# One gate chain for all four sequences in place of one for each half

**Profiler page.** The page is one execution under the profiler, slowest core; times in us unless marked ns, Lnnn a source line. Parts: engine busy times, 40 slices in busy tenths (PEclk is TensorE's granted clock), DMA queues, the critical chain, the costliest instruction groups (busy, mean ns, idle before and its releaser), DMA issues.

```text
span 280.3 us, 4934 instructions
## 1 busy us (share of the span) xinstructions
PE 229.7 (82%) x1540; PEld 195.2 (70%) x1540; DVE 173.6 (62%) x497; ACT 105.5 (38%) x285; POOL 126.6 (45%) x129
## 2 busy tenths in 40 slices
PE   1998876665996996996685575899999999999990
PEld 1897746443874665675484474899999999999980
DVE  3584837499979889999998620334534445445330
ACT  1347469645375685769433540001001010010110
POOL 6220043121375454524788271236455465564642
PEclk9999996895999799799996569689999999999996
DMA  7950198399988676142821055347788798991010
GB/s 207 347 145 13 33 322 289 104 326 233 325 270 273 219 241 198 37 116 57 298 80 39 6 199 149 78 133 241 247 295 251 288 323 273 318 391 31 21 27 17
DMA packets 37674, 52.30 MB, mean 187 GB/s; under 512 B 6387, under 2 KB 22266, under 8 KB 37648
## 3 DMA queue, kind: packets, MB, share of 16 engines
q1 hardware_dynamic: 35344, 47.86, 54.8%
q0 software_dynamic: 2304, 4.12, 4.3%
HBM read 40.92 MB, written 9.58 MB: 180 GB/s over the span
## 4 chain that ended last, share of the span: by engine, by line
PE 50%; DVE 20%; DMA 8%; POOL 7%; issue 6%; ACT 5%; SPq 3%; POOLq 1%; DVEq 0%; ACTq 0%
PE pq L839 23%; PE pq L847 10%; DMA decay<-mrows 4%; POOL small L414 4%; PE pq L691 3%; PE pown L635 3%; PE pown L722 3%; ACT decay L520 2%; POOL xbuf L406 2%; DVE rowsX L1105 2%; PE pq L676 1%; DVE st L1109 1%; DMA rowsX<-in_x_dram 1%; DVE decay L1012 1%; DVE hs L1101 1%
## 5 line engine op out<-in xcount | busy, mean ns | idle before, releaser
L839 PE MATMUL pq<-qkT,W 128*128 128x96 f32 x512 | 68.8, 290 | 0.0
L839 PEld LDWEIGHTS pq<-qkT,W 128*128 128x128 f32 x512 | 66.9, 206 | 0.1
L453 POOL DMA_INDIRECT out_dram<-qkT x32 | 29.1, 911 | 46.9 <-DVE qkT L1250 46.6
L622 ACT ACTIVATE qkT<-pq 128x160 f32<-128x160 f32 x32 | 9.7, 304 | 95.1 <-PE pq L839 95.1
L1241 DVE TENSOR_TENSOR qkT<-pq,qkT 128x160 f32<-128x160 f32 x32 | 10.4, 324 | 47.9 <-ACT qkT L622 47.9
L520 ACT ACTIVATE decay<-decay,tok 128x128 f32<-128x128 f32 x128 | 39.0, 387 | 1.4 <-POOL decay L390 1.4
L390 POOL TENSOR_SCALAR_AFFINE_SELECT decay<-decay 128x1024 f32<-128x1024 f32 x16 | 18.7, 1168 | 41.9 <-DMA decay<-mrows 41.7
L691 PE MATMUL pq<-qm,qkT 128*128 128x512 f32 x64 | 36.2, 695 | 0.0
L722 PE MATMUL pown<-ve,decay 128*128 128x96 f32 x256 | 32.5, 283 | 2.1 <-DVE hs L1033 2.1
L722 PEld LDWEIGHTS pown<-ve,decay 128*128 128x128 f32 x256 | 31.5, 201 | 2.3 <-issue 2.3
L847 PE MATMUL pq<-W,qkT 128*80 128x256 f32 x128 | 33.0, 381 | 0.0
(11 more groups left out here) (141 smaller groups left out, 361.3 us busy)
## 6 DMA issues: line engine op xcount, KB each, us to landing
decay<-mrows SPq DMA_DIRECT2D x16, 512.0 KB, 6.0
W<-in_L_ffn_w_gate_dram SPq DMA_DIRECT2D x32, 256.0 KB, 4.1
W<-in_L_ffn_w_up_dram SPq DMA_DIRECT2D x32, 256.0 KB, 4.4
W<-in_L_ffn_w_down_dram SPq DMA_DIRECT2D x32, 256.0 KB, 5.0
xbuf<-xinit SPq DMA_DIRECT2D x1, 2600.0 KB, 14.6
qkT<-xbuf SPq DMA_DIRECT2D x8, 325.0 KB, 3.7
qm<-qkT SPq DMA_DIRECT2D x64, 32.0 KB, 3.0
out_dram<-base SPq DMA_DIRECT2D x16, 128.0 KB, 2.1
```

The lines of the kernel that those rows point to most:

```text
L453: nc.gpsimd.indirect_dma_start(out=out_rows, out_offset=bass.IndirectOffsetOnAxis(ap=erow[0:C, d % NR, D + 3:D + 4].bitcast(U32), axis=0), ...
L839: last = nc.tensor.matmul(o_, w, extT[:, e % 2, g, :], start=(g == 0), stop=(g == G - 1))
```

**Starting point.**

| what | value |
|---|---|
| time, median of 3 runs | 283.29 us (282.7 to 283.56) |
| the profiled execution, its own time | 282.14 us |
| its span | 280.3 us |
| TensorE (PE) busy | 229.7 us, 82% |
| VectorE (DVE) busy | 173.6 us, 62% |
| ScalarE (ACT) busy | 105.5 us, 38% |
| GpSimd (POOL) busy | 126.6 us, 45% |
| PE busy from 66 to 74 us, mean granted clock | 7.96 us, 0.69 |
| DVE busy from 58 to 66 us and from 66 to 74 us | 7.55 us and 7.72 us |

**Reference program.**

```python
def _mlstm_head(q, k, v, ig, fg):
    log_fg = jax.nn.log_sigmoid(fg)
    cs = jnp.concatenate([jnp.zeros((1, 1), q.dtype), jnp.cumsum(log_fg, axis=0)], axis=0)
    fg_mat_full = cs - cs.T
    log_fg_matrix = jnp.where(ltr, fg_mat_full[1:, 1:], -jnp.inf)
    log_D = log_fg_matrix + ig.T
    max_log_D = jnp.max(log_D, axis=-1, keepdims=True)
    D = jnp.exp(log_D - max_log_D)
    C = (q @ (k.T / jnp.sqrt(DH))) * D
    normalizer = jnp.maximum(jnp.abs(C.sum(-1, keepdims=True)), jnp.exp(-max_log_D))
    return C / (normalizer + EPS) @ v
...
x = x + _L0_xattn_ref(_layernorm(x), ctx, ctx, ...)
x = x + _L0_ffn_ref(_layernorm(x), w_router, w_gate, w_up, w_down)
```

**Modification.** The half becomes the whole: `HB` is the number of sequences and `HN` the number of chunks, so one pass of the chain fills all 32 rows. The calls for the second half leave the loops of all engines, and the waits that kept the two passes apart leave with them.

```diff
-    HB = B // 2
-    HN = NT // 2
+    HB = B
+    HN = NT
...
-        tok = sb("tok", [P, 2, CH, P])
+        tok = sb("tok", [P, 1, CH, P])
...
-        gate_bank, row_bank, tok_bank, dec_bank = (pown, pmisc), (pearly, pmisc), (pstate, pmisc), (pearly, pmisc)
+        gate_bank, row_bank, tok_bank, dec_bank = (pown,), (pearly,), (pstate,), (pearly,)
...
-                    store_m(1)
...
             for n in range(NT):
                 copy_qk(n)
-                if n == HN + 1:
-                    softplus_exp(0)
-                if n == HN + 2:
-                    softplus_ln(0)
+            softplus_exp(0)
+            softplus_ln(0)
             exp_args(0)
             copy_tok(0)
...
-            softplus_exp(1)
             for s in range(NT):
                 if s + 1 < NT:
                     decay_of(s + 1)
-                if s == 0:
-                    softplus_ln(1)
-                if s == 3:
-                    exp_args(1)
-                if s == 4:
-                    copy_tok(1)
...
                 if n >= 1:
                     gates(n - 1)
-                if n == HN + 1:
-                    gate_rows(0)
...
+            gates(NT - 1)
+            gate_rows(0)
             scores(0)
             token_gates(0)
             state_decays(0)
-            gates(NT - 1)
-            gate_rows(1)
...
-                if s == 3:
-                    token_gates(1)
-                if s == 4:
-                    state_decays(1)
...
-            norm_x(HN)
-            stats_x(4)
-            norm_x(HN + 1)
-            norm_x(HN + 2)
-            norm_x(HN + 3)
+            for n in range(2 * CH, NT):
+                norm_x(n)
+                if n == 2 * CH:
+                    stats_x(4)
             copy_gates(0)
-            norm_x(HN + 4)
             add_bias(0)
-            norm_x(HN + 5)
             sum_log_forget(0)
-            norm_x(HN + 6)
             running_max(0)
-            norm_x(HN + 7)
             exp_arguments(0)
             select_decays(0)
-            copy_gates(1)
             copy_decays(0)
...
-                if s == 0:
-                    add_bias(1)
-                if s == 1:
-                    sum_log_forget(1)
-                if s == 2:
-                    running_max(1)
-                    exp_arguments(1)
-                if s == 3:
-                    select_decays(1)
-                if s == 4:
-                    copy_decays(1)
```

More of the change, by code:

```diff
@@ L339, in _ @@
                 sp.wait_ge(m_in[b], 16)
-            sp.wait_ge(exps_ready, 2)
-            sp.wait_ge(args_ready, 4)
+            sp.wait_ge(exps_ready, 1)
+            sp.wait_ge(args_ready, 2)
             for e in range(NSLOT - LATE, NSLOT):
@@ L469, in softplus_exp @@
                 act.wait_ge(gatesT_done, f + 1)
[L470 to L473, removed]
+                act.wait_ge(par_in2, 16 * (1 + 2 * B))
                 nc.scalar.activation(logf[0:R, :], row_bank[f][R:2 * R, :], ACT.Abs,
@@ L513, in decay_of @@
                 b, c = divmod(n, CH)
-                if n == HN:
-                    act.wait_ge(tok_ready, 2)
                 f, r0 = n // HN, 3 * R + b % HB * NH
@@ L534, in norm_x1 @@
                 if n == 0:
-                    act.wait_ge(chsel_ready, 2)
+                    act.wait_ge(chsel_ready, 1)
                 if n >= 2:
@@ L650, in token_gates @@
                 pe.wait_ge(args_ready, 2 * f + 2)
-                if f == 1:
-                    pe.wait_ge(gatesT_copied, 2)
                 for c in range(CH):
@@ L658, in state_decays @@
                 pe.wait_ge(chsel_ready, f + 1)
[L659 to L662, removed]
+                pe.wait_ge(gatesT_copied, 1)
                 nc.tensor.matmul(dec_bank[f][:, 0:2 * HB * G], headrow[R:2 * R, :],
@@ L766, in transpose_x1 @@
                 if n == 0:
-                    pe.wait_ge(chdec_ready, 2)
+                    pe.wait_ge(chdec_ready, 1)
                 for g in range(G):
@@ L904, in copy_gates @@
                 dve.wait_ge(gates_done, (f + 1) * HN)
[L905 to L908, removed]
+                dve.wait_ge(cstb_set, 2)
                 pgate = gate_bank[f][:, 0:HN * 2 * NH].rearrange("p (b c g h) -> p c g b h", b=HB, c=CH, g=2)
@@ L932, in running_max @@
                 step(V.tensor_tensor_scan(m_row[0:R, :], a_row[0:R, :], a_row[0:R, :], -3.0e38, ALU.max, ALU.max))
-                if f == 1:
-                    for b in range(HB):
-                        dve.wait_ge(m_in[b], 16)
                 V.tensor_scalar(neg_row[0:R, :], m_row[0:R, :], -1.0, None, ALU.mult).then_inc(m_ready, 1)
@@ L940, in exp_arguments @@
             def exp_arguments(f):
-                if f == 1:
-                    dve.wait_ge(tokT_done, 1)
                 mr = m_row[0:R, :].rearrange("p (c i) -> p c i", c=CH)
@@ L956, in select_decays @@
                 dve.wait_ge(exps_ready, f + 1)
-                if f == 1:
-                    dve.wait_ge(chdec_done, 1)
                 V.tensor_tensor(chsel[R:2 * R], bgmask[R:2 * R, 0:HB * G].unsqueeze(2).broadcast_to([R, HB * G, 2]),
@@ L1173, in _ @@
                 decay_scores(s)
-                if s + 1 == HN:
-                    dve.wait_ge(tok_ready, 2)
-                    dve.wait_ge(chdec_ready, 2)
                 if s + 1 < NT and (s + 1) % CH < CH - 1:
```

**Predicted.** It took a serial stretch to bound the kernel up to about 40 us and VectorE to set the pace from about 52 us to the loop's end; 283.3 + 8.7 (later start) - 6.7 (shorter loop) = 285.3 us, range 282.0 to 288.8.

**Effect.** Change in run time: +2.8%.

The changed kernel took 291.95 us (median of 4 runs, 287.11 to 292.97) against 283.02 us before (median of 4 runs); the ratio is 1.0281 with a 95% interval of 1.0185 to 1.0377, so it is slower by 2.8%. This ratio leaves out the two longest executions of the changed kernel, and the one profiled first, of 292.97 us, is among them, so the changed kernel was run again in a second session: 291.31 us (290.38 to 293.75) against 281.59 us before, ratio 1.0411 (1.0315 to 1.0507).

What follows compares the result with a forecast made beforehand.

Steps and rivals of the forecast that it cites:

- the loop starts later, by 8.7 us: Start of the chunk loop: gate rows transposed 9.4 us later, less 0.7 us taken back, so about 8.7 us later.
- 9.4 were forecast: Ahead of the loop: gate rows transposed after six further TensorE steps, at about 32.1 us in place of 22.69.
- the chain behind them is 0.7 us shorter: From gate rows to last row operation: chunk work such as a 0.59 us copy leaves, 0.7 us taken back.
- VectorE's loop gets 6.7 us shorter: Chunk loop: the second chain leaves VectorE, its two gapless pieces of 1.95 and 4.79 us give together 6.7 us.
- The two pieces of the chain that were counted: VectorE's second chain before the change: gapless from 54.35 to 56.30 us and from 61.02 to 65.81 us, together 6.7 us.
- the forecast put the chain's operations at nothing: Second chain's operations ahead of 52 us: they fell beside a wait for TensorE and give nothing.
- The step that failed: Chunk loop: second maxima store and late mask leave the sync queue, TensorE may take back part; net zero.
- the expert stage only shifts: Stage of the experts: it should only shift, with no gain or loss of its own.
- The way to the other side: Chunk loop: late store and mask held more, 11 us back in place of 6.7, about 281 us; faster had 0.22.
- the brake that was forecast: Chunk loop: TensorE, busy 7.96 of 8 us from 66 to 74, may take back part of VectorE's gain.
- The forecast sum, 2.0 us slower: Whole kernel: 283.3 + 8.7 - 6.7 = 285.3 us; slower by over 0.3% had chance 0.61.

Runs made afterwards that it cites:

- the four other kernels of this study: Changed kernel, fill issued before loop, 283.57 us; kernel before: the same, 280.71 us; second store of maxima two loads later, 282.45 us; both, 279.01 us.

**Why the prediction was wrong, with two of its terms right.**

The main cause of the measured outcome: the sync engine issues a store of 2600 KB, the fill of the experts' buffer, from inside the chunk loop, and the loop in the changed kernel stands still until it has landed. With that one store issued before the loop the changed kernel took 283.57 us, 1.0003 times the kernel before (0.9938 to 1.0067), where it is otherwise 1.0281 (1.0185 to 1.0377) and, in a second session, 1.0411 (1.0315 to 1.0507). In the traces the fill in the loop costs the changed kernel 4.9 us more than the kernel before: with the fill in the loop of both, the changed kernel's last product of scores and decays starts 6.8 us later, and with the fill moved in both, 1.9 us later. What moving the store won beyond that, 4.0 us in either kernel, arose ahead of the fill's place in the loop, with TensorE's granted clock sooner back at 1.00 or not below it; its cause stays open.

- That the loop starts later, by 8.7 us: right. The first product of scores and decays starts at 50.23 us in place of 41.36, 8.9 us later. Of this, the gate rows are transposed 9.8 us later (9.4 were forecast), and the chain behind them is 0.7 us shorter, as forecast.
- That VectorE's loop gets 6.7 us shorter: the size was right, and up to chunk 4 it came: there the product starts only 1.95 us later than before. With the fill out of the loop in both kernels, the loop is 7.1 us shorter through the change. That the total fits is in part luck. The two pieces of the chain that were counted, between the products of chunks 1 and 3, brought 5.7 us with the fill in the loop and 5.1 us without it; another 1.7 us and 1.6 us came between chunks 0 and 1, where the forecast put the chain's operations at nothing.
- The step that failed is the one that says that the second store of the maxima and the late mask behind it (GpSimd's mask of chunk 6, whose load was issued after that store) leave the sync queue, that TensorE may take back part of the gain, and lets the two cancel. The store left, and the late mask did not: it was not the store that made it late. What stands ahead of it in the queue is the fill. In the kernel before it was issued at 55.75 us and landed at 70.4 us, and VectorE worked on its second chain meanwhile. With the later start it is issued at 64.01 us and lands at 78.2 us, and VectorE, which has lost the second chain, stands idle for 6.1 us between the products of chunks 4 and 5. The queries of chunk 5 and the maxima of chunk 6 lie behind it: TensorE waited 6.95 us for the first, GpSimd 8.92 us for the second, and the lag behind the kernel before went from 1.95 us to 7.4 us within one chunk. So most of VectorE's 6.7 us was never to be had here: it was work in the shadow of a transfer. The test of that in the kernel before: with its second store of the maxima moved behind two more loads, the load of chunk 6's maxima went out 9.9 us earlier, its mask came 1.3 us earlier, with a fill that itself went out 1.5 us earlier, and the time was 0.9979 (0.9939 to 1.0019) of what it had been.
- That the expert stage only shifts: right to about a microsecond. From the last product to the end it takes 138.6 us before and 139.9 us after, and 140.0 to 140.8 us in the four other kernels of this study, three of them without the change, so that this microsecond is not put down to it.
- The way to the other side, that the late mask held the loop before and that the loop gets back 11 us, did not come about; it saw the right transfer and put its lateness down to the wrong cause. TensorE's pace, the brake that was forecast, wasn't it either: with the fill issued before the loop TensorE worked 6.29 of the 8 us from 74 to 82 us, with its full granted clock of 1.00.

The forecast sum, 2.0 us slower, is what the change costs where the fill doesn't stand in the loop (1.0070, worked out from two runs, but no larger than its uncertainty, so it is not confirmed). The measured loss is that plus the wait for the fill. In the two traces the lag adds up to the difference of the spans: 8.9 us at the start, 6.9 us won back by chunk 4, 5.5 us lost at chunk 5, 0.7 us won back by the end of the loop and 1.3 us lost in the expert stage make 8.1 us.

How the queue behaves: the load of 512 KB that was issued 0.8 us behind the fill landed at 79.1 us, 0.9 us after the fill. A query transfer of only 32 KB, issued 5.3 us behind the fill, took 9.8 us and landed at 79.1 us too, where the median of such transfers is 2.8 us. That speaks for the order of the queue and against a mere share of the bandwidth; no run tells the two apart by issuing the fill from another engine's queue. The page "DMA: Bandwidth & Descriptors" of the Trainium skill, section "Queues, rings and completion order", says: "On each SDMA engine descriptors are consumed in ring order, but data descriptors carry no barrier, so a later one may finish its write before an earlier one". The trace agrees with the first half. For the second the traces show only whole transfers and not one engine's descriptors: in the kernel before, a query transfer issued 0.4 us behind a load of the maxima landed 0.6 us ahead of it (71.1 us against 71.7). What could have been read from the profile before is its list of transfers, with `xbuf<-xinit`, 2600.0 KB and 14.6 us, and the mask behind it, for which GpSimd waited 7.42 us.

**What to carry to other kernels.**

Before the work of a busy engine is counted as gain, look for what it ran beside: a transfer in flight, queued ahead of the next chunk's inputs, gives the same busy share to an engine that would otherwise wait. When a change moves the start of a loop, every transfer that the loop issues moves with it, and the large ones should be asked for by size, by when they land and by who is queued behind. A large store that nothing needs soon belongs in a stretch where the transfer engines are idle, as here from 23 to 32 us, where the traces of both kernels show 0 GB/s; issued at 21.34 us, it was through by 33.5 us.

**What the runs showed of the hardware that was not expected.**

A large transfer in a queue can hold the issuing engine too, not only the transfers behind it. In the changed kernel the load right behind the fill took 4.35 us to issue and the four query spreads 4.66 us together, where the median of the loads is 0.38 us and four spreads take 2.52 us. With the fill issued before the loop the same issues took 0.38 us and 2.52 us. Not every issue during the transfer is held: in the kernel before, the next load was issued 9 us behind the store, 5.6 us before that landed, and took 0.34 us. The other thing is the second price of a stall: TensorE's granted clock fell to a mean of 0.61 in the 8 us in which it mostly waited and 0.75 in the next 8, with 0.50 (1.2 GHz in place of 2.4) from 76 to 84 us, and the scores right behind the wait took twice as long, 3.78 us against 1.91.
